# A quarter of the softmax sums of six blocks moves from TensorE and GpSimd to an accumulating DMA

## Chip, cores and metric

The kernel runs on all 8 cores of one Trainium2 chip, one image of the batch on each, with no exchange between cores. The metric is the device time of the slowest core in microseconds (us): 892.6 us is the median of three runs (891.25 to 892.63).

## What is computed

Four layers follow one another on an image of 64 channels and 64x64 pixels (N = 4096). Layers 0, 1 and 3 hold an attention of every pixel over every pixel; layer 2 is a pair of binarised 3x3 convolutions.

```python
# layer 0: q, k, v are 1x1 convolutions to 32 channels of the quantised x
z = softmax(einsum('bqc,bck->bqk', q, k), axis=-1)
z = einsum('bqk,bkc->bqc', z, v)
...
# layer 1: softmax of a similarity exp(-|q - k|^2 / (2 sigma^2)), values of 64 channels
# layer 3:
scores = einsum('bkn,bkm->bnm', f, g)
beta = softmax(scores, axis=1)
out = gamma[0] * einsum('bcn,bnm->bcm', h, beta) + xf
```

A softmax is computed here as exponentials, their product with the values, and their sums over the keys (the denominators), by which the product is divided at the end of a block. The change is about who makes these sums.

## The kernel before

**Blocks, chunks, slots.** The queries of a layer are cut into 4 blocks of 1024 (`BLOCKS`), the keys into 32 chunks of 128 (`CHUNKS`). One step is one chunk of keys against one block of queries: 128 steps a layer. The program is written out slot by slot, and in each slot each engine does a fixed list of things; semaphores alone hold the engines together.

**One step of layer 0 or 3.** TensorE makes the scores, 128 keys by 1024 queries (`score`, L993). ScalarE takes their exponential into one of six buffers `probs` (`PBUF = 6`; L832 in layer 0, in layer 3 two halves at L827). Two slots later TensorE weighs the values with them (`weigh_quarters` L1018 in layer 0, `weigh` L1035 in layers 1 and 3). TensorE also makes, for the next block, the maxima of the scores (L1119, some two matmuls a slot), which VectorE reduces (L1187); two or three banks of PSUM go round for them.

**The sums.** Each chunk's `probs` (128x1024, fp32, 512 KB) must be added up over the 32 chunks of a block, by one of three ways which tables choose. `TENSOR_CHUNKS`: TensorE multiplies the chunk with ones, right behind the product with the values (L1018 `ps_o<-probs,ones` in layer 0, `add_up` L1048 `ps_d<-probs,ones` in layers 1 and 3). `VECTOR_CHUNKS`: VectorE adds it to `sum_v` (L1430); in layers 0 and 3 only the last block has such chunks. `POOL_CHUNKS`: all others; GpSimd adds them to `sum_p` (`pool_part_of_sums`, L661), one slot after the exponential (`POOL_LAG = 1`). At a block's end TensorE multiplies `sum_p`, and `sum_v` if there is one, with ones as well. There are two buffers of each sum, for even and odd blocks.

**Who waits.** TensorE, ScalarE, VectorE and GpSimd each work in order. Before ScalarE writes a `probs` buffer again it waits in `free_probs` for the readers of the chunk of six steps ago: for TensorE's product and for the engine that added it up. GpSimd's other duties stand in the same order: quantising in layers 0 (`quantise_weighted` L606 to L599, `quantise_end`), the parts of maxima and norms (L638 to L622). The DMAs of the kernel before are all issued by SyncE: inputs, placing of q and k, outputs.

The change touches the tables, `free_probs`, `weigh_quarters`, `denominators`, `vector_part_of_sums`, and GpSimd's loop over slots.

Of the kernel before, what the change touches and what calls it, by code (L numbers as in the profile page):

```python
# [34 lines left out]
D = 32  # L35
# [39 lines left out]
def chunks_where(taken):  # L75
# [3 lines left out]
TENSOR_CHUNKS = {0: [chunks_where(lambda c: c % 3 == 2 or c >= CHUNKS - 3)]  # L79
                 + [[3, 4, 7, 10, 11, 14, 17, 20, 23, 26, 28, 30, 31]] * (BLOCKS - 2)  # L80
# [3 lines left out]
                 3: [chunks_where(lambda c: c >= 9 and c % 2 or c == CHUNKS - 2)] * (BLOCKS - 1)  # L84
# [5 lines left out]
POOL_CHUNKS = {L: [[c for c in range(CHUNKS) if c not in VECTOR_CHUNKS[L][j] and c not in TENSOR_CHUNKS[L][j]]  # L90
# [3 lines left out]
def vector_sums(L, j):  # L94

    return sum(max(len(chunks) - 1, 0) for chunks in VECTOR_CHUNKS[L][:j])

# [216 lines left out]
def program(nc, a_x, a_wall, a_fq, a_conv, a_convn, a_vec, a_cst, out):  # L314
    ctx = ExitStack()
    with ctx:
# [157 lines left out]
        pool_sum = sems("pool_sum")  # L474

# [97 lines left out]
        def _(pool):  # L573
# [88 lines left out]

            for n in range(KEYS_STEP):
                start_with(n)
# [11 lines left out]
            for slot in range(SLOTS):  # L676
# [6 lines left out]
                for L in LAYERS:  # L683
                    before = attention_step(slot, POOL_LAG[L])
                    if before and before[0] == L:
                        pool_part_of_sums(*before)
# [9 lines left out]
        def _(act):  # L696
# [86 lines left out]
            def free_probs(L, g):  # L783

                n = LAYERS.index(L) * STEPS + g - PBUF
                if n < 0:
                    return
                user, o = LAYERS[n // STEPS], n % STEPS
                act.wait_ge(pv_done[user], o + 1)
                j, c = o // CHUNKS, o % CHUNKS  # L790
                if c in VECTOR_CHUNKS[user][j]:
                    act.wait_ge(vector_sum[user], vector_sums(user, j) + max(VECTOR_CHUNKS[user][j].index(c), 1))
                elif c in POOL_CHUNKS[user][j]:
                    act.wait_ge(pool_sum[user], pool_sums(user, j) + max(POOL_CHUNKS[user][j].index(c), 1))

# [50 lines left out]
        def _(pe):  # L846
# [155 lines left out]
            def weigh_quarters(j, c, p):  # L1002
# [6 lines left out]
                if last:  # L1009
# [3 lines left out]
                    if VECTOR_CHUNKS[0][j]:  # L1013
                        pe.wait_ge(vector_sum[0], vector_sums(0, j + 1))
                        work.append((ones[:, 0:D], sum_v[j % 2], width))
                for n, (left, right, col) in enumerate(work):
# [35 lines left out]
            def denominators(L, j):  # L1052
# [4 lines left out]
                if VECTOR_CHUNKS[L][j]:  # L1057
                    pe.wait_ge(vector_sum[L], vector_sums(L, j + 1))
                    add_up(sum_v[j % 2], not begun, False)
# [109 lines left out]
        def _(dve):  # L1169
# [246 lines left out]
            def vector_part_of_sums(L, g):  # L1416
# [8 lines left out]
                elif L:  # L1425
# [146 lines left out]
```

## Time and profile before

| | |
|---|---|
| median of 3 runs | 892.6 us (891.25 to 892.63) |
| profiled execution | 890.85 us; its slowest core, core 2, spans 888.9 us |
| spans of the 8 cores | 877.5 to 888.9 us |
| busy on core 2 | TensorE 800.9 us (90%), GpSimd 603.5 (68%), ScalarE 598.3 (67%), VectorE 520.0 (58%) |
| first exponentials of layer 0, layer 3 | 66.7 us, 657.6 us from the start |
| DMA | 7.51 MB over the span, idle after the inputs but for small moves |

The busy share of an engine is an average over stages with different limits, so stretches are read by themselves: a block of layer 0 or 3 runs from the exponential of its chunk 0 to that of the next block's chunk 0, 50 to 66 us. TensorE's matmuls are pipelined: how much later the next group starts on the chain of waits tells a group's cost there, and not the 380 to 640 ns that one matmul takes from end to end. The granted clock of TensorE is given as a share of 2.4 GHz.

### The profile page before, as it was taken

The page shows a single profiled execution, that of the slowest core. Times are in us where ns is not written, and L with a number is a line of the kernel's source. Part 1 is how long each engine was busy: PE and PEld are TensorE (multiplying, and loading weights), DVE is VectorE, ACT ScalarE, POOL GpSimd, SP SyncE. Part 2 cuts the span into 40 slices and gives each one's busy share as a digit, 9 for nine tenths or more (in the row PEclk, how much of TensorE's full clock was granted, in tenths as well). Part 3 has the DMA queues.
Part 4 walks back from the last instruction along what each step waited for, and adds up shares of the span by engine and source line. Part 5 has one row for each costly group of instructions (what it writes and reads, how often), then busy time and mean ns, then how long its engine had stood idle before and what let it go on. Part 6 is the DMA issues. An engine that isn't in the chain of part 4 may idle for free.

```text
span 888.9 us, 13337 instructions; the slowest of 8 cores (877.5 to 888.9 us)
## 1 busy us (share of the span) xinstructions
PE 800.9 (90%) x5128; PEld 227.9 (26%) x5128; DVE 520.0 (58%) x742; ACT 598.3 (67%) x738; POOL 603.5 (68%) x355
## 2 busy tenths in 40 slices
PE   4879999999997979899999999866989999999996
PEld 1232333333332222122121222241222222222221
DVE  6757868767733733119730030285768778788397
ACT  2555555565584778899999999445646656666673
POOL 8506859959867748569979899500029768597595
PEclk9788999999998999899999999987559999999999
DMA  4100000000000000000000000000000000000000
GB/s 129 44 11 2 1 1 1 19 1 1 20 1 1 20 1 18 1 1 1 1 1 0 1 1 1 1 1 1 0 1 1 1 1 13 1 13 1 1 13 12
DMA packets 6111, 7.51 MB, mean 8 GB/s; under 512 B 1824, under 2 KB 4512, under 8 KB 6048
## 3 DMA queue, kind: packets, MB, share of 16 engines
q1 hardware_dynamic: 6048, 6.67, 2.8%
q8 instruction: 40, 0.66, 0.3%
q14 instruction: 23, 0.19, 0.1%
HBM read 2.86 MB, written 1.05 MB: 4 GB/s over the span
## 4 chain that ended last, share of the span: by engine, by line
PE 62%; DVE 13%; ACT 10%; issue 8%; POOL 5%; DMA 0%; ACTq 0%; DVEq 0%; SPq 0%; POOLq 0%
PE ps_o L1035 19%; PE ps_s L993 10%; PE ps_m L1119 8%; PE ps_o L1018 8%; PE ps_d L1048 5%; ACT probs L802 4%; DVE sum_v L1430 3%; POOL sum_p L661 2%; ACT sim L822 2%; DVE maxes L1187 2%; PE ps_s L1119 1%; PE ps_d L1072 1%; PE ps_d L894 1%; PE ps_s L1095 1%; PE ps_s L1096 1%
## 5 line engine op out<-in xcount | busy, mean ns | idle before, releaser
L661 POOL TENSOR_TENSOR sum_p<-sum_p,probs 128x1024 f32<-128x1024 f32 x199 | 487.0, 2447 | 66.3 <-ACT probs L832 20.7
L1035 PE MATMUL ps_o<-probs,values 128*64 128x512 f32 x1024 | 279.6, 624 | 15.0 <-ACT probs L802 10.7
L1187 DVE TENSOR_REDUCE maxes<-ps_m 128x1 f32<-128x512 f32 x318 | 210.7, 687 | 70.2 <-PE ps_m L1119 61.7
L832 ACT ACTIVATE probs<-ps_s 128x1024 f32<-128x1024 f32 x128 | 130.4, 1024 | 100.2 <-PE ps_s L993 96.0
L827 ACT ACTIVATE probs<-ps_s 128x512 f32<-128x512 f32 x256 | 138.3, 597 | 83.3 <-PE ps_s L993 66.9
L993 PE MATMUL ps_s<-q,k 128*128 128x512 f16 x512 | 160.1, 395 | 4.8 <-ACT k L698 3.0
L822 ACT ACTIVATE sim<-ps_s 128x1024 f32<-128x1024 f32 x128 | 130.6, 1094 | 9.7 <-PE ps_s L993 9.5
L802 ACT ACTIVATE probs<-sim 128x2048 f32<-128x2048 f32 x64 | 126.8, 1982 | 2.0 <-POOL sum_p L661 1.9
L1119 PE MATMUL ps_m<-k,q 96*128 96x512 f16 (+1 forms) x318 | 113.7, 398 | 7.1 <-ACT q L812 3.6
L1018 PE MATMUL ps_o<-probs,values 128*32 128x256 f32 x1024 | 84.7, 402 | 0.5 <-ACT unnorm L698 0.5
L570 DVE COPY unnorm<-ps_o 128x512 f32<-128x512 f32 x4 | 2.8, 692 | 136.6 <-PE ps_d L1048 136.6
L1430 DVE TENSOR_TENSOR sum_v<-sum_v,probs 128x1024 f32<-128x1024 f32 x32 | 72.1, 2254 | 13.4 <-ACT probs L832 6.6
L1035 PEld LDWEIGHTS ps_o<-probs,values 128*64 128x64 f32 x1024 | 51.3, 136 | 104.3 <-issue 59.8
L661 POOL TENSOR_TENSOR sum_p<-probs 128x1024 f32<-128x1024 f32 x12 | 29.3, 2438 | 71.1 <-ACT probs L832 27.4
L638 POOL TENSOR_SCALAR own<-own 128x8 f32<-128x8 f32 x8 | 1.6, 196 | 110.3 <-DVE own L1284 110.3
L993 PEld LDWEIGHTS ps_s<-q,k 128*128 128x128 f16 x512 | 36.5, 99 | 120.5 <-issue 58.8
L993 PE MATMUL ps_s<-k,q 32*128 32x512 f16 x256 | 52.8, 390 | 1.6 <-ACT probs L827 1.6
L1187 DVE TENSOR_REDUCE maxes<-ps_s 128x1 f32<-128x512 f32 x66 | 45.2, 685 | 15.2 <-PE ps_m L1119 9.9
L1119 PEld LDWEIGHTS ps_m<-k,q 96*128 96x128 f16 (+1 forms) x318 | 27.6, 95 | 101.2 <-DVE maxes L1187 78.3
L1048 PE MATMUL ps_d<-probs,ones 128*32 128x256 f32 x624 | 50.3, 394 | 0.0
L1182 DVE CUSTOM_DVE_ANT_0 sim<-ps_s,sim 128x512 f32<-128x512 f32 x44 | 30.1, 691 | 11.3 <-ACT sim L781 9.4
L781 ACT ACTIVATE sim<-ps_s 128x512 f32<-128x512 f32 x44 | 26.2, 597 | 12.9 <-PE ps_s L1101 7.6
(203 smaller groups left out, 715.1 us busy)
## 6 DMA issues: line engine op xcount, KB each, us to landing
xin<-in_x SPq DMA_DIRECT2D x4, 256.0 KB, 7.5
out<-x SPq DMA_DIRECT2D x4, 256.0 KB, 2.0
q<-high SPq DMA_DIRECT2D x28, 32.0 KB, 1.9
k<-high SPq DMA_DIRECT2D x28, 32.0 KB, 1.8
x<-in_convn SPq DMA_DIRECT2D x1, 576.0 KB, 9.7
q<-low SPq DMA_DIRECT2D x14, 32.0 KB, 1.9
k<-low SPq DMA_DIRECT2D x14, 32.0 KB, 1.8
wall<-in_wall SPq DMA_DIRECT2D x1, 416.0 KB, 6.1
```

The lines of the kernel that those rows point to most:

```text
L661: tt(total[:, :], other, probs_of(L, g), ALU.add).then_inc(pool_sum[L], 1)
L802: act.activation(probs[:, to:to + 2, :], sim[:, at:at + 2, :], ACT.Exp).then_inc(probs_ready[1], 1)
L822: act.activation(sim[:, g % 4, :], s_tile(g), ACT.Exp).then_inc(sim_ready, 1)
L827: act.activation(probs_of(L, g)[:, bank(t)], landing(score_bank(L, g, t)), ACT.Exp)\
L832: act.activation(probs_of(L, g), s_tile(g), ACT.Exp).then_inc(probs_ready[L], 1)
L993: mm = pe.matmul(ps_s[:, at, :], keys, queries, start=True, stop=True)
L1018: mm = pe.matmul(ps_o[D * a:D * (a + 1), col:col + width], left, right[:, a * width:(a + 1) * width], start=(c == 0 and n == 0), stop=(las ...
L1035: mm = pe.matmul(ps_o[half(t), :], values[L][:, c, :], probs_of(L, g)[:, bank(t)], start=(c == 0), stop=(c == CHUNKS - 1))
L1048: mm = pe.matmul(ps_d[D * a:D * (a + 1), 0:width], ones[:, 0:D], part[:, a * width:(a + 1) * width], start=start, stop=stop)
L1119: pe.matmul(landing(at), left, right, start=True, stop=True).then_inc(max_ready[L], 1)
L1187: dve.tensor_reduce(maxes[:, at:at + 1], landing(max_bank(L, i)), AX.X, ALU.max).then_inc(max_taken[L], 1)
L1430: tt(total, other, probs_of(L, g), ALU.add).then_inc(vector_sum[L], 1)
```

## The change

Chunks 3, 7, 11, 15, 19, 23 and 27 of blocks 0, 1 and 2 of layers 0 and 3 (`QUEUE_CHUNKS`, 7 in each of 6 blocks, 42 in all) go a fourth way: GpSimd issues a DMA from `probs` to `sum_v`, a plain copy for the first of a block and one that accumulates (`accum_op=ALU.add`) for the other six. Before each accumulating one GpSimd waits until the one before it has landed. `TENSOR_CHUNKS` loses chunks: layer 0 has 8, 7, 7, 7 in its blocks where it had 12, 13, 13, 7; layer 3 has 8, 8, 8, 3 where it had 13, 13, 13, 3. `sum_v` costs one product with ones at the end of each of the six blocks. GpSimd adds fewer chunks: layer 0 has 17, 18, 18, 10 on its list where it had 20, 19, 19, 10, layer 3 has 17, 17, 17, 15 where it had 19, 19, 19, 15. Layer 1 and the last block of layers 0 and 3 keep their tables.

```diff
--- before.py
+++ after.py
@@ -76,24 +76,33 @@
     return [c for c in range(CHUNKS) if taken(c)]
 
 
-TENSOR_CHUNKS = {0: [chunks_where(lambda c: c % 3 == 2 or c >= CHUNKS - 3)]
-                 + [[3, 4, 7, 10, 11, 14, 17, 20, 23, 26, 28, 30, 31]] * (BLOCKS - 2)
+TENSOR_CHUNKS = {0: [[5, 8, 14, 17, 20, 25, 30, 31]]
+                 + [[4, 10, 14, 20, 25, 30, 31]] * (BLOCKS - 2)
                  + [[5, 7, 11, 13, 27, 30, 31]],
                  1: [chunks_where(lambda c: c >= 10 and c % 3 == 2 or c >= CHUNKS - 2)]
                  + [chunks_where(lambda c: c >= 10 and c % 3 == 1 or c >= CHUNKS - 2)] * (BLOCKS - 1),
-                 3: [chunks_where(lambda c: c >= 9 and c % 2 or c == CHUNKS - 2)] * (BLOCKS - 1)
+                 3: [[9, 13, 17, 21, 25, 29, 30, 31]] * (BLOCKS - 1)
                  + [chunks_where(lambda c: c >= CHUNKS - 3)]}
 
 VECTOR_CHUNKS = {0: [[]] * (BLOCKS - 1) + [chunks_where(lambda c: c % 2 == 0 and c < CHUNKS - 2)],
                  1: [[0, 2, 3, 5, 6, 7, 8, 15, 16]] + [[]] * (BLOCKS - 1),
                  3: [[]] * (BLOCKS - 1) + [chunks_where(lambda c: c % 2 and c < CHUNKS - 3)]}
-POOL_CHUNKS = {L: [[c for c in range(CHUNKS) if c not in VECTOR_CHUNKS[L][j] and c not in TENSOR_CHUNKS[L][j]]
+
+QUEUE_CHUNKS = {L: [chunks_where(lambda c: L != 1 and j < BLOCKS - 1 and c % 4 == 3 and c < CHUNKS - 4) for j in range(BLOCKS)]
+                for L in LAYERS}
+POOL_CHUNKS = {L: [[c for c in range(CHUNKS)
+                    if c not in VECTOR_CHUNKS[L][j] and c not in TENSOR_CHUNKS[L][j] and c not in QUEUE_CHUNKS[L][j]]
                    for j in range(BLOCKS)] for L in LAYERS}
 
 
 def vector_sums(L, j):
 
     return sum(max(len(chunks) - 1, 0) for chunks in VECTOR_CHUNKS[L][:j])
+
+
+def queue_sums(L, j):
+
+    return 16 * sum(len(chunks) for chunks in QUEUE_CHUNKS[L][:j])
 
 
 def pool_sums(L, j):
@@ -472,6 +481,7 @@
         pv_done = sems("pv_done")
         vector_sum = sems("vector_sum")
         pool_sum = sems("pool_sum")
+        queue_sum = sems("queue_sum", (0, 3))
 
         unnorm_ready = sems("unnorm_ready")
         den_ready = sems("den_ready", (1, 3))
@@ -660,6 +670,26 @@
                 other = probs_of(L, j * CHUNKS + chunks[0]) if n == 1 else total[:, :]
                 tt(total[:, :], other, probs_of(L, g), ALU.add).then_inc(pool_sum[L], 1)
 
+            def queue_part_of_sums(L, g):
+
+                j, c = g // CHUNKS, g % CHUNKS
+                if c not in QUEUE_CHUNKS[L][j]:
+                    return
+                n = QUEUE_CHUNKS[L][j].index(c)
+                two_before = block_before(L, j, 2)
+                if n == 0 and two_before:
+
+                    pool.wait_ge(*sums_read(*two_before))
+                if n:
+
+                    pool.wait_ge(queue_sum[L], queue_sums(L, j) + 16 * n)
+                pool.wait_ge(*probs_done(L, g))
+                total = sum_v[j % 2][:, :]
+                if n == 0:
+                    pool.dma_start(total, probs_of(L, g)).then_inc(queue_sum[L], 16)
+                else:
+                    pool.dma_start(total, probs_of(L, g), accum_op=ALU.add).then_inc(queue_sum[L], 16)
+
             for n in range(KEYS_STEP):
                 start_with(n)
             pool.wait_ge(sizes_ready, 1)
@@ -683,6 +713,7 @@
                 for L in LAYERS:
                     before = attention_step(slot, POOL_LAG[L])
                     if before and before[0] == L:
+                        queue_part_of_sums(*before)
                         pool_part_of_sums(*before)
                 for kind, *of in TASKS[slot - 1] if slot else ():
                     if kind == "zq":
@@ -790,6 +821,8 @@
                 j, c = o // CHUNKS, o % CHUNKS
                 if c in VECTOR_CHUNKS[user][j]:
                     act.wait_ge(vector_sum[user], vector_sums(user, j) + max(VECTOR_CHUNKS[user][j].index(c), 1))
+                elif c in QUEUE_CHUNKS[user][j]:
+                    act.wait_ge(queue_sum[user], queue_sums(user, j) + 16 * (QUEUE_CHUNKS[user][j].index(c) + 1))
                 elif c in POOL_CHUNKS[user][j]:
                     act.wait_ge(pool_sum[user], pool_sums(user, j) + max(POOL_CHUNKS[user][j].index(c), 1))
 
@@ -1013,6 +1046,9 @@
                     if VECTOR_CHUNKS[0][j]:
                         pe.wait_ge(vector_sum[0], vector_sums(0, j + 1))
                         work.append((ones[:, 0:D], sum_v[j % 2], width))
+                    if QUEUE_CHUNKS[0][j]:
+                        pe.wait_ge(queue_sum[0], queue_sums(0, j + 1))
+                        work.append((ones[:, 0:D], sum_v[j % 2], width))
                 for n, (left, right, col) in enumerate(work):
                     for a in range(4):
                         mm = pe.matmul(ps_o[D * a:D * (a + 1), col:col + width], left, right[:, a * width:(a + 1) * width],
@@ -1056,6 +1092,10 @@
                     into(SPARE)
                 if VECTOR_CHUNKS[L][j]:
                     pe.wait_ge(vector_sum[L], vector_sums(L, j + 1))
+                    add_up(sum_v[j % 2], not begun, False)
+                    begun = True
+                if QUEUE_CHUNKS[L][j]:
+                    pe.wait_ge(queue_sum[L], queue_sums(L, j + 1))
                     add_up(sum_v[j % 2], not begun, False)
                     begun = True
                 pe.wait_ge(pool_sum[L], pool_sums(L, j + 1))
@@ -1422,7 +1462,7 @@
                 total = sum_v[j % 2][:, :]
                 if n > 1:
                     dve.wait_ge(vector_sum[L], vector_sums(L, j) + n - 1)
-                elif L:
+                else:
 
                     dve.wait_ge(*sums_read(*block_before(L, j, 2)))
                 dve.wait_ge(*probs_done(L, g))
```

TensorE in layer 3, a block past its chunk 9 (L993 scores, L1035 product with the values, L1048 product with ones, L1119 maxima). Before:

```order
L993 MATMUL ps_s<-k,q 128x512 x2
L1119 MATMUL ps_s<-k,q 128x512
L1035 MATMUL ps_o<-probs,values 64x512 x2
L1119 MATMUL ps_m<-k,q 128x512
L993 MATMUL ps_s<-k,q 128x512 x2
L1119 MATMUL ps_m<-k,q 128x512
L1035 MATMUL ps_o<-probs,values 64x512 x2
L1048 MATMUL ps_d<-probs,ones 32x256 x4
L1119 MATMUL ps_s<-k,q 128x512
```

And of the change, a stretch between two chunks with a product with ones (the same lines are L1026, L1071, L1084 and L1159):

```order
L1071 MATMUL ps_o<-probs,values 64x512 x2
L1084 MATMUL ps_d<-probs,ones 32x256 x4
L1159 MATMUL ps_s<-k,q 128x512
L1159 MATMUL ps_m<-k,q 128x512
L1026 MATMUL ps_s<-k,q 128x512 x2
L1159 MATMUL ps_m<-k,q 128x512
L1071 MATMUL ps_o<-probs,values 64x512 x2
L1159 MATMUL ps_s<-k,q 128x512
L1026 MATMUL ps_s<-k,q 128x512 x2
L1159 MATMUL ps_m<-k,q 128x512
L1071 MATMUL ps_o<-probs,values 64x512 x2
L1159 MATMUL ps_m<-k,q 128x512
```

Every second chunk had its product with ones, now every fourth has; nothing else of TensorE's order moves there.

GpSimd in the same place, from the end of one block of layer 3 to that of the next. Before:

```order
L661 TENSOR_TENSOR sum_p<-probs 128x1024
L661 TENSOR_TENSOR sum_p<-sum_p,probs 128x1024 x16
L638 TENSOR_SCALAR own<-own 128x8
L620 CAST own_parts<-own 128x8
L622 TENSOR_TENSOR own_parts<-own,own_parts 128x8
L661 TENSOR_TENSOR sum_p<-sum_p,probs 128x1024
```

And of the change:

```order
L671 TENSOR_TENSOR sum_p<-probs 128x1024
L671 TENSOR_TENSOR sum_p<-sum_p,probs 128x1024
L689 DMA sum_v<-probs 128x1024
L671 TENSOR_TENSOR sum_p<-sum_p,probs 128x1024 x3
...
L691 DMA sum_v<-probs 128x1024
L671 TENSOR_TENSOR sum_p<-sum_p,probs 128x1024 x2
L691 DMA sum_v<-probs 128x1024
L671 TENSOR_TENSOR sum_p<-sum_p,probs 128x1024 x2
```

Between two DMAs GpSimd has two adds of its own in most of the block, and a DMA, with its wait for the landing of the last, stands ahead of the adds behind it.

## Rows read from the trace of the kernel before

**Rows 1.** The page of core 2: busy time by engine; clock granted to TensorE, in 40 slices.

```profile
PE 800.9 (90%) x5128; PEld 227.9 (26%) x5128; DVE 520.0 (58%) x742; ACT 598.3 (67%) x738; POOL 603.5 (68%) x355
...
PEclk9788999999998999899999999987559999999999
```

**Rows 2.** Windows from chunk 3's to chunk 27's exponential: the six blocks, layer 0 first.

```profile
core 2: us, PE busy (x) PEld busy (x) DVE busy (x) ACT busy (x) POOL busy (x), PEclk, DMA share, GB/s
73.88:117.05 43.17, 42.76 (x358) 13.79 (x357) 34.81 (x53) 24.57 (x25) 37.34 (x16) 1.00 0.00 1
135.60:182.28 46.68, 46.20 (x386) 16.49 (x385) 36.26 (x57) 26.31 (x29) 42.53 (x27) 1.00 0.04 10
201.44:248.10 46.66, 46.19 (x386) 16.48 (x385) 36.11 (x56) 27.38 (x32) 42.38 (x27) 1.00 0.04 10
665.04:704.96 39.92, 39.88 (x269) 9.76 (x267) 32.85 (x52) 26.82 (x50) 33.28 (x15) 1.00 0.01 1
721.07:762.39 41.32, 39.73 (x273) 9.23 (x270) 34.60 (x52) 26.06 (x49) 35.76 (x16) 1.00 0.02 7
778.45:819.76 41.31, 39.74 (x273) 9.23 (x270) 34.59 (x52) 26.07 (x49) 35.73 (x16) 1.00 0.02 7
sum 259.06, PE 254.50 PEld 74.97 DVE 209.23 ACT 157.21 POOL 227.02; mean PE 42.42 PEld 12.49 DVE 34.87 ACT 26.20 POOL 37.84
```

**Rows 3.** The chain of waits in layer 0, block 2: start, us on the chain, what.

```profile
220.61 1.00 PE ps_o L1018 x16
...
222.58 0.57 PE ps_o L1018 x8
```

**Rows 4.** The chain of waits in layer 3, block 1.

```profile
745.43 1.01 PE ps_o L1035 x4
746.44 0.57 PE ps_d L1048 x8
747.01 0.32 PE ps_m L1119
747.33 0.01 PE ps_s L993 x2
```

**Rows 5.** Groups of instructions by line and form, whole span: busy us, mean ns, idle before.

```profile
L1018 PE MATMUL ps_o<-probs,ones 128*32 128x256 f32 x360 | 29.1, 395 | 0.0
...
L1048 PE MATMUL ps_d<-probs,ones 128*32 128x256 f32 x624 | 50.3, 394 | 0.0
```

**Rows 6.** Windows again: all of block 1 of layer 0 and of layer 3.

```profile
129.37:195.05 65.68, 63.53 (x537) 22.46 (x537) 46.98 (x73) 36.12 (x39) 52.71 (x39) 0.97 0.03 7
...
715.16:772.54 57.38, 54.48 (x387) 12.95 (x386) 45.47 (x70) 35.23 (x65) 43.33 (x21) 1.00 0.02 6
```

**Rows 7.** Timeline of GpSimd in four places: start, us, instruction, merged repeats.

```profile
142.72 9.65 POOL L661 TENSOR_TENSOR sum_p<-sum_p,probs 128x1024 f32<-128x1024 f32 x4
152.35 0.70 POOL L595 TENSOR_SCALAR t<-x,vec 128x512 f32<-128x512 f32 x1
...
755.61 2.36 POOL L661 TENSOR_TENSOR sum_p<-sum_p,probs 128x1024 f32<-128x1024 f32 x1 [1.28 <-ACT probs L827]
...
843.72 19.19 POOL L661 TENSOR_TENSOR sum_p<-sum_p,probs 128x1024 f32<-128x1024 f32 x6
```

**Rows 8.** Waits by who waited for whom, whole span: total us, times, longest.

```profile
POOL sum_p L661 <- ACT probs L832: 48.1, 21, 8.2
...
ACT probs L827 <- POOL sum_p L661: 8.3, 8, 1.2
```

**Rows 9.** DMA issues: KB each, median us from issue to landing.

```profile
out<-x SPq DMA_DIRECT2D x4, 256.0 KB, 2.0
q<-high SPq DMA_DIRECT2D x28, 32.0 KB, 1.9
...
x<-in_convn SPq DMA_DIRECT2D x1, 576.0 KB, 9.7
```

**Rows 10.** A window that holds one 256 KB store and no other DMA.

```profile
790.90:793.00 2.10, 1.25 (x8) 0.39 (x8) 2.08 (x4) 1.14 (x3) 2.10 (x1) 1.00 0.33 125
```

**Rows 11.** Group of VectorE's reductions, whole span.

```profile
L1187 DVE TENSOR_REDUCE maxes<-ps_m 128x1 f32<-128x512 f32 x318 | 210.7, 687 | 70.2 <-PE ps_m L1119 61.7 <-PE ps_s L1119 6.9
```

## Prediction, made before the changed kernel ran

> **What bounds the kernel now.** I read the page first, for the engines' shares and the clock [rows 1]. TensorE is busy nine tenths of the span and no other engine more than seven, but the share says nothing of a stage, and the change only touches six blocks of it. So I cut those out: windows from the exponential of chunk 3 to that of chunk 27, which is just the stretch in which the seven DMAs of a block will be issued [rows 2]. TensorE is busy 254.5 of 259.1 us there, at its full clock (1.00, the 2.4 GHz level) in all six. VectorE has 209.2, GpSimd 227.0, ScalarE 157.2. TensorE is the bound, and a product taken from it should shorten the block by what it takes on the chain.
>
> The chain of waits gives that price. In layer 0 a slot with a product with ones holds 1.00 us at L1018, one without it 0.57: 0.43 us each [rows 3]. In layer 3 the product is a piece of its own, 0.57 us at L1048 [rows 4]. The mean of one matmul, 395 ns, is not the price, since eight records make one product and run into each other; the groups serve to count: 360 / 8 = 45 products of chunks in layer 0 and 624 / 8 = 78 in layers 1 and 3 [rows 5], which is what the tables give.
>
> The waits show the others' room. GpSimd waited 48 us in layer 0 for exponentials, and ScalarE waited for GpSimd's adds 8.3 us in layer 3 [rows 8]. GpSimd is thus mostly fed late, but in places it is already what ScalarE waits for. In all of block 1 it is busy 52.7 of 65.7 us in layer 0 and 43.3 of 57.4 in layer 3 [rows 6].
>
> **What the change takes off TensorE.** Layer 0: products of chunks fall by 4, 6 and 6 in its first three blocks, and each block gets one for `sum_v`, so 3 + 5 + 5 = 13 fewer, at 0.43: 5.6 us. Layer 3: 5 fewer and one more in three blocks, 12 at 0.57: 6.8 us. Together **12.4 us**. All but a few lie inside the windows of rows 2, where nothing else is at its bound: 12.0 of it shortens them, from 259.1 to 247.1 us.
>
> **VectorE** keeps its work. In layer 3 it is busy 34.6 us of a window of 41.3 [rows 2], which becomes 41.3 - 4 x 0.57 = 39.0: near, not over. Three maxima in a slot take it 3 x 0.69 = 2.1 us [rows 11], more than TensorE's slot of about 1.33 us without the product (1.01 + 0.32, rows 4); until now the product of every second chunk covered such slots. I take 0.3 us a block for it, 1 us in all. The new wait of VectorE at layer 0's last block is for products two blocks back, long done: nothing.
>
> **GpSimd** loses 11 adds of 2.4 us [rows 7] and gets 42 DMAs to issue. No row of this trace shows GpSimd issuing one. Call the time that it holds the engine g. Below, nothing; above, an add that sweeps the same 128x1024, 2.4 us [rows 7]. I take 1.0 us, nearer to the 0.70 us of a small sweep [rows 7] than to the add. Block 1 of layer 0 then has 52.7 - 2.4 + 7.0 = 57.3 us of work in about 63.5 us. Inside its window it is tighter: of 15 adds there some 14 stay, so 42.5 - 2.4 + 7.0 = 47.1 us against 46.7 - 2.2 = 44.5. GpSimd falls 2.6 us behind. The six buffers hide that in the middle of a block (a chunk is written over more than 9 us after its exponential), but at the end TensorE waits for `sum_p`, and chunks 28 and 29 are now both GpSimd's. I take 1 us at the end of blocks 1 and 2 of layer 0, 2 us in all. In layer 3 the window has 35.8 - 4.8 + 7.0 = 38.0 in 39.0: nothing.
>
> Here a page weighs against my figure. The Trainium skill ("DMA: Bandwidth & Descriptors", Anatomy of one DMA) calls the writing of descriptors "small, variable"; by it the 2 us at the ends of blocks vanish and the result would be 881. The trace cannot say.
>
> **The DMA itself**, from the end of the issue to its landing, sits on a chain of its own: each waits for the one before. A 256 KB store kept the 16 DMA engines busy 0.33 x 2.1 = 0.69 us [rows 10] and landed 2.0 us after its issue, so 1.3 us are fixed; a 32 KB move inside SBUF takes 1.9 [rows 9]. 512 KB are 1.4 us of engine time; an accumulate must also read what it adds to, so I count the time twice, 2.8 us. That makes 1.3 to 1.9 + 2.8 = 4.1 to 4.7 us, and with g = 1.0 a DMA needs **Q = 5.1 to 5.7 us** from issue to landing. Bounds: 2.7 us (one pass, g nothing), and 9.7 us, the slowest large transfer of the trace [rows 9], which had company.
>
> Q is paid only if it is longer than four slots, since the DMAs stand four chunks apart. With TensorE as the bound four slots will take (41.3 - 2.3) / 6 = 6.5 us in layer 3 and 7.4 us in layer 0 [rows 2]. Q = 5.7 stays under both. ScalarE writes the buffer again six steps on, later still. The SP queue's moves share the DMA engines, at a share of 0.04 at most [rows 2]: nothing. So the DMA costs nothing, its cover being the four slots; without it, see the first rival. In layer 3 GpSimd stands relieved of chunks 3 and 7, where ScalarE waited for it, which may return a little; I take nothing for it.
>
> **Sum:** -12.4 + 1 + 2 = -9.4 us. The profiled execution took 890.85 us around a span of 888.9, so it becomes 881.4; it lies 1.75 us under the median of 892.6, from which the forecast is **883.2, say 883 us**. With the small costs at nothing it is 880, with them doubled 886.
>
> **Rival 1, slower: the chain of DMAs becomes the bound.** There are 36 accumulating DMAs, each four chunks behind the last. Once Q is over the four slots, GpSimd stands before its `wait_ge`, the adds behind it are late, `free_probs` holds ScalarE, and TensorE gets no exponentials. The 36 intervals then take 36 Q instead of the 259.1 us of now: it decides at Q = 7.2 on the whole, and in layer 3 the gain already goes from 6.5 on. Q = 7.5 gives 270, 10.9 us more: 904. Q = 8 gives 288: 922. For it: my doubling is a guess, and one transfer of 9.7 us stands in the rows. Against: that one came from a crowd of loads, while lone transfers are quick. Chance 0.20, with Q near 7 (no difference) another 0.03.
>
> **Rival 2: GpSimd becomes the bound by issuing.** At g = 1.5 layer 0's windows want 50.6 us in 44.5, the six buffers hide about half of that, and I lose 4 to 5 us: 888. At g = 2.0 each of its blocks 1 and 2 wants 64.3 us in 63.5 with its stalls not even counted, the whole gain goes, and it is 893 to 903. For it: the windows of rows 2 are 91% full now. Against: eleven adds leave. Chance 0.13, of which 0.04 slower and 0.02 no difference.
>
> **Rival 3: VectorE keeps GpSimd from issuing.** Where both engines add from SBUF, GpSimd's add takes 19.19 / 6 = 3.2 us instead of 2.4 [rows 7], so they share a way. In the six blocks VectorE reduces out of PSUM, and beside that the adds stay at 9.65 / 4 = 2.4 [rows 7]. If issuing were held by each reduction, g would grow by up to 0.69, which is the case g = 1.7 of rival 2: about 888 to 893. The Trainium skill ("SBUF — State Buffer", Who interferes with whom) says that descriptor generation waits only for VectorE's two-port modes, which a reduction never enters; rows 7 agree as far as adds go. Chance 0.03, mostly still faster.
>
> **Rival 4: the products leave, the end stays.** If VectorE's maxima or the hand-over at block ends took the freed time, it would be 891 to 893. Windows with TensorE 98% busy speak against it. Chance 0.03.
>
> **Chances.** The forecast has 0.58. About 0.2% (1.8 us) is what a measurement of this kernel can tell from no change. Faster by more: 0.58 and 0.10 from rivals 2 and 3, 0.68. Within it: 0.08. Slower: 0.24. For the range: from 879 (small costs at nothing, and a little back in layer 3) up to 904, which takes in rivals 2 to 4 and the first third of rival 1; left out are Q over 7.5 (0.14) and surprises. The likeliest case's own range is 879 to 886.
>
> **What would show it.** Right: windows from chunk 3 to chunk 27 of about 42, 44.5, 44.5, 38, 39 and 39 us, TensorE still over 95% busy at clock 1.00 in them; DMAs landing 4 to 5 us after GpSimd is done with the issue; no wait of GpSimd for a landing; GpSimd's issue near 1 us; a wait of TensorE for GpSimd of about 1 us at the ends of blocks 1 and 2 of layer 0. Wrong: chunk 3 to chunk 27 at 6 Q in every block, GpSimd idle before its DMAs (rival 1); GpSimd at 100% with ScalarE waiting for `sum_p` (rival 2); issues that vary with VectorE's work (rival 3); equal blocks with TensorE idle (rival 4).

## The result and the profile after

The changed kernel takes 877.7 us (median of 4 runs, 877.6 to 882.0) where the kernel before took 892.3 on the same chip: a ratio of 0.9853, 95% interval [0.9829, 0.9876]. It is faster by 14.6 us; the forecast was 9.6.

The profiled execution of the change is the longest of its four, 882.03 us, through one core. The spans of the cores (from the first to the last instruction) show it:

```profile
core 2: 874.1 us, clock 0.946
core 3: 880.2 us, clock 0.935
core 4: 873.9 us, clock 0.946
```

The other five lie between 870.6 and 874.8 us. So I read core 2 here, which is also the core whose rows stand above; its span fell from 888.9 to 874.1 us, 14.8 us less. For sizes I give the median over the eight cores, whose span went from 884.8 to 874.0, 10.8 us less.

The windows from chunk 3's to chunk 27's exponential, which answer to [rows 2]:

```profile
core 2: us, PE busy (x) PEld busy (x) DVE busy (x) ACT busy (x) POOL busy (x), PEclk, DMA share, GB/s
73.35:115.22 41.87, 41.53 (x334) 13.01 (x333) 34.90 (x54) 24.58 (x25) 32.51 (x19) 1.00 0.37 76
132.22:176.85 44.63, 44.09 (x346) 15.21 (x345) 36.15 (x57) 26.21 (x30) 43.19 (x31) 1.00 0.36 76
194.49:239.11 44.62, 44.10 (x346) 15.22 (x345) 36.02 (x56) 27.28 (x31) 42.81 (x31) 1.00 0.36 76
654.16:692.03 37.87, 37.80 (x239) 9.32 (x239) 32.98 (x53) 26.82 (x50) 33.70 (x19) 1.00 0.41 84
707.31:747.88 40.57, 38.06 (x251) 9.04 (x250) 35.70 (x53) 26.05 (x48) 35.94 (x20) 1.00 0.39 85
763.21:805.31 42.10, 39.60 (x251) 9.19 (x250) 35.70 (x53) 26.06 (x49) 35.91 (x20) 0.96 0.38 82
```

Four of the six came out as forecast (42, 44.5, 44.5 and 38 us), with TensorE 99% busy in them. The last two did not: 40.57 and 42.10 where 39 stood, TensorE idle for 2.5 us in each, and in the last the granted clock is under full.

The DMAs, by the group of issues (KB each, median us from issue to landing) and by GpSimd's timeline:

```profile
sum_v<-probs POOLq DMA_DIRECT2D x42, 512.0 KB, 4.6
```

```profile
144.06 0.89 POOL L691 DMA_DIRECT2D sum_v<-probs  x1
```

An accumulating DMA holds GpSimd for 0.88 us and lands 4.6 us after its issue began (forecast: 1.0, and Q = 5.1 to 5.7). The plain copy at the start of each block holds it for 0.61 us and lands after 3.0. Almost nobody waits for a landing: on core 2 two waits in the whole span end with one, 0.6 us of GpSimd's and 0.4 of ScalarE's.

Block lengths by the median core tell the rest (a block runs from its first exponential to the next block's):

| us | L0 b0 | b1 | b2 | b3 | L1 b0 | L1 b3 to L3 | L3 b0 | b1 | b2 |
|---|---|---|---|---|---|---|---|---|---|
| before | 61.4 | 65.7 | 61.1 | 60.9 | 70.4 | 148.5 | 57.6 | 57.4 | 56.1 |
| after | 59.5 | 62.0 | 59.1 | 64.9 | 69.4 | 147.3 | 54.7 | 55.9 | 56.1 |
| after less before | -1.9 | -3.7 | -2.0 | +4.0 | -1.0 | -1.2 | -2.9 | -1.5 | 0.0 |

What isn't listed agrees within 0.4 us. The windows make 7.4 us of the gain, the starts and ends of blocks the rest. Three entries need a cause of their own: block 3 of layer 0, whose tables are unchanged and which yet grew by 4.0; layer 3's block 2, which gained nothing; and layer 0's block 1, which gained 1.6 us more than its window did.

**Layer 0, start of block 3.** GpSimd's timeline and the chain of waits there:

```profile
243.01 0.90 POOL L691 DMA_DIRECT2D sum_v<-probs  x1 [0.24 <-issue]
243.67 0.94 POOL L640 TENSOR_SCALAR norm<-norms,vec 128x8 f32<-128x8 f32 x2
...
245.60 4.78 POOL L671 TENSOR_TENSOR sum_p<-sum_p,probs 128x1024 f32<-128x1024 f32 x2
```

```profile
249.15 1.03 ACT probs L865
250.19 0.29 issue
250.48 3.59 PE ps_o L1054 x32
```

GpSimd begins its last two adds, of chunks 28 and 29, at 245.60 and ends them at 250.4. TensorE's last products of the block begin at 250.48, right then: before them it waits in `weigh_quarters` for `sum_p`, and it had stood still for 2.2 us. (The chain names an exponential that ended at 250.18, but these products need none later than chunk 31's, over by 246.4.) They run at half clock:

```profile
250.00:254.00 4.00, 3.52 (x33) 1.61 (x34) 0.00 (x0) 0.18 (x1) 0.38 (x1) 0.57 0.02 4
248.00:250.00 2.00, 0.29 (x2) 0.00 (x0) 0.00 (x0) 1.95 (x3) 1.96 (x1) 1.00 0.00 0
```

TensorE was busy 0.29 of 2 us, and then the granted clock is 0.57, near the 1.2 GHz level. The 32 matmuls take 3.59 us on the chain; at full clock they take 1.91 (experiment 7). All eight cores of the change have this stretch from about 250 us on, and none had it before.

The 4.0 us of the table is not its price, though. Before, block 3 had two kinds of cores, by how often the clock fell later in the block. Here are the whole of it on core 1 and on core 2 of the kernel before (us, busy times of TensorE, its weight loads, VectorE, ScalarE and GpSimd, granted clock):

```profile
255.76:316.16 60.40, 50.11 (x486) 16.67 (x478) 30.18 (x22) 40.87 (x48) 43.06 (x28) 0.97 0.03 8
256.12:320.19 64.07, 54.33 (x486) 17.23 (x478) 30.75 (x22) 41.09 (x48) 42.42 (x28) 0.89 0.03 7
```

Cores 0, 2 and 5 took 64.1 us, the other five 60.3 to 61.0, and the median falls among the five. The three long ones were also the three slowest cores of the chip. On core 2 block 3 went from 64.1 to 65.2 us, only 1.1 more.

**Layer 3, blocks 1 and 2.** VectorE adds a finished block's result to x during the next block. Its multiply-add for block 1, of the change, and then one for block 0 of the kernel before:

```profile
774.49 2.48 DVE L1452 SCALAR_TENSOR_TENSOR x<-zt,vec,x 128x512 f32<-128x512 f32 x1
```

```profile
731.92 1.61 DVE L1412 SCALAR_TENSOR_TENSOR x<-zt,vec,x 128x512 f32<-128x512 f32 x1
```

It takes 2.48 us, not 1.61, and GpSimd is adding beside it. Of the change and then of the kernel before:

```profile
773.15 0.87 POOL L691 DMA_DIRECT2D sum_v<-probs  x1
773.92 2.49 POOL L671 TENSOR_TENSOR sum_p<-sum_p,probs 128x1024 f32<-128x1024 f32 x1
776.58 2.59 POOL L671 TENSOR_TENSOR sum_p<-sum_p,probs 128x1024 f32<-128x1024 f32 x1 [0.17 <-ACT probs L860]
```

```profile
730.62 2.35 POOL L661 TENSOR_TENSOR sum_p<-sum_p,probs 128x1024 f32<-128x1024 f32 x1
```

The multiply-add starts 0.57 us after the add at 773.92 began and ends 0.56 us after it is over. Before, it started 1.30 us after its add and also ended 0.56 us behind it. TensorE waits for VectorE's maxima behind it, and the chain continues:

```profile
777.00 1.30 DVE maxes L1227 x2
778.30 0.05 issue
778.35 0.38 PE ps_s L1159
778.73 1.15 PE ps_o L1071 x4
779.88 1.01 PE ps_d L1084 x8
```

```profile
780.00:783.00 3.00, 3.00 (x16) 0.42 (x11) 1.37 (x3) 1.09 (x2) 0.97 (x2) 0.52 0.59 113
```

The product with ones takes 1.01 us where [rows 4] has 0.57, at a granted clock of 0.52. In block 1 the multiply-add is as long, but the clock stays up.

**Layer 0, blocks 0 and 1.** The kernel before had such a stretch at the end of either block (block 1 begins at 129.37 and ends at 195.05). Before:

```profile
122.00:126.00 4.00, 2.73 (x21) 1.02 (x20) 1.38 (x2) 1.71 (x2) 2.55 (x2) 0.86 0.00 0
126.00:130.00 4.00, 3.86 (x31) 1.19 (x33) 2.03 (x4) 1.65 (x2) 0.00 (x0) 0.72 0.00 0
...
190.00:194.00 4.00, 4.00 (x26) 0.93 (x18) 1.63 (x4) 1.02 (x1) 1.38 (x1) 0.61 0.01 2
```

Six of its cores have them; of the change's, only core 7 has one, at the end of block 0. The two without them before (3 and 7) need 64.2 us for block 1 and not 65.7, and against these the gain is 2.2 us, that of the window.

### The profile page after: what moved, and what is told of

Read it like the earlier page. It is cut to its first block, busy times and chain, and to the rows that moved or that the text cites. A ratio compares the mean times of both kernels' runs of the same rounds, so it can differ in the third digit from the quotient of the medians.

```text
span 880.2 us, 12998 instructions; the slowest of 8 cores (870.6 to 880.2 us)
## 1 busy us (share of the span) xinstructions
PE 786.6 (89%) x4928; PEld 223.4 (25%) x4928; DVE 522.1 (59%) x742; ACT 598.4 (68%) x738; POOL 612.5 (70%) x386
## 4 chain that ended last, share of the span: by engine, by line
PE 57%; DVE 14%; ACT 11%; issue 10%; POOL 7%; DMA 0%; ACTq 0%; DVEq 0%; SPq 0%; POOLq 0%
PE ps_o L1071 18%; PE ps_s L1026 9%; PE ps_m L1159 8%; PE ps_o L1054 7%; POOL sum_p L671 5%; ACT probs L835 4%; PE ps_d L1084 4%; DVE sum_v L1470 3%; ACT sim L855 2%; DVE maxes L1227 2%; PE ps_s L1159 1%; ACT probs L865 1%; PE ps_d L927 1%; PE ps_s L1135 1%; PE ps_s L1136 1%
## 5 line engine op out<-in xcount | busy, mean ns | idle before, releaser
L671 POOL TENSOR_TENSOR sum_p<-sum_p,probs 128x1024 f32<-128x1024 f32 x188 | 466.6, 2482 | 56.4 <-ACT probs L865 18.0
L1071 PE MATMUL ps_o<-probs,values 128*64 128x512 f32 x1024 | 280.4, 626 | 15.0 <-ACT probs L835 10.8
L1026 PE MATMUL ps_s<-q,k 128*128 128x512 f16 x512 | 159.0, 393 | 4.8 <-ACT k L729 3.0
L1159 PE MATMUL ps_m<-k,q 96*128 96x512 f16 (+1 forms) x318 | 112.9, 398 | 8.7 <-DVE maxes L1227 4.1
L1470 DVE TENSOR_TENSOR sum_v<-sum_v,probs 128x1024 f32<-128x1024 f32 x32 | 71.5, 2234 | 12.4 <-ACT probs L835 6.3
L1071 PEld LDWEIGHTS ps_o<-probs,values 128*64 128x64 f32 x1024 | 51.4, 136 | 103.9 <-issue 58.1
L671 POOL TENSOR_TENSOR sum_p<-probs 128x1024 f32<-128x1024 f32 x12 | 29.3, 2439 | 59.3 <-ACT probs L860 22.0
L1026 PEld LDWEIGHTS ps_s<-q,k 128*128 128x128 f16 x512 | 36.3, 98 | 120.0 <-issue 58.3
L1159 PEld LDWEIGHTS ps_m<-k,q 96*128 96x128 f16 (+1 forms) x318 | 27.4, 94 | 107.7 <-DVE maxes L1227 87.6
L1026 PE MATMUL ps_s<-k,q 32*128 32x512 f16 x256 | 53.0, 391 | 1.6 <-ACT probs L860 1.6
L1084 PE MATMUL ps_d<-probs,ones 128*32 128x256 f32 x504 | 41.1, 399 | 0.0
```

Source lines behind the costliest of these rows:

```text
L671: tt(total[:, :], other, probs_of(L, g), ALU.add).then_inc(pool_sum[L], 1)
L1026: mm = pe.matmul(ps_s[:, at, :], keys, queries, start=True, stop=True)
L1071: mm = pe.matmul(ps_o[half(t), :], values[L][:, c, :], probs_of(L, g)[:, bank(t)], start=(c == 0), stop=(c == CHUNKS - 1))
L1084: mm = pe.matmul(ps_d[D * a:D * (a + 1), 0:width], ones[:, 0:D], part[:, a * width:(a + 1) * width], start=start, stop=stop)
L1159: pe.matmul(landing(at), left, right, start=True, stop=True).then_inc(max_ready[L], 1)
L1470: tt(total, other, probs_of(L, g), ALU.add).then_inc(vector_sum[L], 1)
```

## Experiments

Edits are shown against the changed kernel. Blocks and windows are medians over the cores; ratios are against the kernel before, run beside each version on the same chip.

**1 and 2. One layer at a time.** e1_layer0 gives layer 3 its old table and no queue, e2_layer3 the same for layer 0. The edit of e1_layer0:

```diff
-                 3: [[9, 13, 17, 21, 25, 29, 30, 31]] * (BLOCKS - 1)
+                 3: [chunks_where(lambda c: c >= 9 and c % 2 or c == CHUNKS - 2)] * (BLOCKS - 1)
...
-QUEUE_CHUNKS = {L: [chunks_where(lambda c: L != 1 and j < BLOCKS - 1 and c % 4 == 3 and c < CHUNKS - 4) for j in range(BLOCKS)]
+QUEUE_CHUNKS = {L: [chunks_where(lambda c: L == 0 and j < BLOCKS - 1 and c % 4 == 3 and c < CHUNKS - 4) for j in range(BLOCKS)]
```

> The change in layer 0 alone; layer 3 has its old table and no DMA. Theory: each layer gains by itself. Layer 0's three blocks shorten by 1.9 + 3.7 + 2.0 = 7.6 us on the median core, of which 5.6 us are products and the rest a half-clock stretch at the end of blocks 0 and 1 that falls away; the wait of TensorE for GpSimd at the start of block 3 gives up to 4 us of it back. I expect 885 to 888 us, layer 3's blocks at 57.6, 57.4 and 56.1 us as before. Rival (the parts help one another, for instance through the clock that layer 0 leaves behind): layer 3's blocks change too, by over 0.5 us.

> The change in layer 3 alone. Theory: its blocks come out at 54.7, 55.9 and 56.1 us as in the changed kernel, 4.4 us less than before, and layer 0 as before: 887 to 889 us. Block 2 gains nothing because VectorE's division (the multiply-add into x) takes 2.5 us in place of 1.6 beside an add of GpSimd and TensorE's clock then halves for 3.4 us. If the missing 2.3 us of block 2 came from layer 0's DMAs or from anything ahead of layer 3, block 2 would be at 54 us here.

Measured: 885.4 us, ratio 0.9916 [0.9888, 0.9944], and 887.6 us, 0.9948 [0.9930, 0.9965]: 7.1 and 4.9 us less than before, 12.0 together, against 14.6 for both at once, a gap within the intervals. Both times are in the expected ranges, and each layer's windows are those of the whole change. e2_layer3 also shows the half-clock stretches at the ends of layer 0's blocks 0 and 1 on six cores, e1_layer0 on none: they go with layer 0's tables. And e2_layer3, with layer 0's old tables, has seven cores whose block 3 of layer 0 takes 64.1 to 64.3 us: how many cores have the long kind differs between the two.

**3. The same tables, nobody adds the 42 chunks.** e3_no_dma issues no DMA and uses `sum_p` again in place of `sum_v`, so that TensorE's work stays the same; nobody waits for a landing, and the denominators lack the 42 chunks.

```diff
-                        queue_part_of_sums(*before)
...
-                        pe.wait_ge(queue_sum[0], queue_sums(0, j + 1))
-                        work.append((ones[:, 0:D], sum_v[j % 2], width))
+                        work.append((ones[:, 0:D], sum_p[j % 2], width))
```

> The changed kernel without its 42 DMAs and without the waits for them: chunks 3, 7 to 27 of six blocks are left out of the denominators, and the product of sum_v with ones is made of sum_p instead, so TensorE's work is that of the change. Theory: the DMAs cost little, GpSimd's 0.88 us of issue each being what they cost: at the end of block 2 of layer 0 the wait for sum_p shrinks from about 4 us to 1 or less, and VectorE's division may meet another phase of GpSimd's adds. I expect 872 to 876 us, the windows from chunk 3 to 27 unchanged within 0.5 us except in layer 3's blocks 1 and 2. Rival (landing times hold ScalarE or TensorE back somewhere): windows shorter by 1 us or more in layer 0 as well, 870 us or less.

Measured: 874.3 us, 0.9798 [0.9780, 0.9816]. The DMAs, issue and all, cost 3.4 us. They show at one place: block 3 of layer 0 takes 59.5 us and not 64.9 (and block 2 58.5, not 59.1); the other blocks are within 0.2 us of the change's. That is 6.0 us; 1.2 of it is set off by a first exponential that comes later here, for which I have no cause. GpSimd still does chunks 28 and 29 last, but from 245.38 - 127.25 = 118.1 us after block 1's first exponential, where the change does so at 245.60 - 125.62 = 120.0, 1.9 us later. TensorE waits 1.3 us there and not 2.2, and its clock stays up:

```profile
250.00:254.00 4.00, 3.36 (x51) 1.83 (x52) 1.00 (x1) 2.55 (x3) 0.17 (x1) 1.00 0.00 0
```

Layer 3's two windows are 40.4 and 42.0 here as well: what went wrong there isn't the DMA's doing. Two cores (0 and 4) also split the loss of block 2. Their multiply-add is as long as the others' (2.33 us), but the clock stays up, and their window of block 2 is 1.5 us shorter, as on core 0:

```profile
759.69:800.12 40.43, 38.07 (x251) 9.05 (x250) 35.57 (x53) 26.05 (x49) 31.03 (x14) 1.00 0.02 7
```

**4. The chain of DMAs made longer.** In e4_relay SyncE waits for each landing in layer 3 and issues a 512 KB move between unused tables; GpSimd, ScalarE and TensorE wait for that one.

```diff
+                    sp.wait_ge(queue_sum[3], sent)
+                    sp.dma_start(tab[:, BLOCK:2 * BLOCK], tab[:, 0:BLOCK]).then_inc(relayed, 16)
...
-                    pool.wait_ge(queue_sum[L], queue_sums(L, j) + 16 * n)
+                    pool.wait_ge(*queue_landed(L, queue_sums(L, j) + 16 * n))
```

> In layer 3 each accumulating DMA is followed by a plain 512 KB DMA from SyncE inside a spare tile, and GpSimd, ScalarE and TensorE wait for that one in its place: the time from issue to (relayed) landing grows from 4.6 us to some 7.4 (4.6 + 1.3 fixed + 1.4 of data + 0.1 to 0.3), GpSimd's issue stays 0.88 us. Theory (the chain of DMAs becomes the bound once it is longer than four slots): the windows from chunk 3 to chunk 27 in layer 3 go from 37.9, 40.6 and 42.1 us to 6 x 7.5 = 45 us each, 14 us more in all, and the kernel to about 892 us. Rival (the six buffers of probs hide it, only the landing of each chunk by itself matters): windows grow by less than 2 us each, 878 to 884 us.

Measured: 904.8 us, 1.0143 [1.0118, 1.0168]. The windows are 46.0, 47.4 and 45.7 us, and the waits name the chain (us in total, times, longest):

```profile
tab<-tab SPq DMA_DIRECT2D x21, 512.0 KB, 2.9
```

```profile
POOL sum_v L709 <- DMA tab<-tab: 29.9, 13, 4.0
ACT probs L878 <- DMA tab<-tab: 25.7, 12, 4.2
```

4.6 + 2.9 = 7.5 us by six gives 45.0. So rival 1 is how a longer chain would act, and the change has its Q well below it. But it costs twice what I expected (27 us over the change, not 14), since ScalarE also waits for chunk 27's and block ends take up what is late: the blocks are 65.1, 64.1 and 61.7 us, where 54.7, 55.9 and 56.1 stood.

**5. The issue made longer.** e5_issue puts a memset of an unused table before each DMA on GpSimd.

```diff
+                step.do(pool.memset(tab[:, 0:BLOCK], 0.0))
```

> Ahead of each of the 42 DMAs GpSimd clears 128x1024 of a spare tile, about 0.9 us, and waits for it: its cost of a DMA doubles to 1.8 us, while the time from issue to landing stays 4.6 us. Theory (GpSimd's time is free in the middle of a block and costs at the ends, and in layer 0 more than in layer 3): the windows of layer 0's blocks 1 and 2 grow by 1 to 3 us each, the wait at the start of its block 3 by up to 3 us, layer 3 by at most 1 us a block: 883 to 889 us. Rival (there is room for it everywhere but at that one wait): windows unchanged within 0.3 us, 880 us or less.

```profile
L687 POOL MEMSET tab<- 128x1024 f32 x42 | 40.0, 952 | 2.7 <-ACT probs L861 1.8
```

Measured: 904.7 us, 1.0142 [1.0114, 1.0170], 27 us over the change for 42 x 0.95 = 40.0 us on GpSimd; I had expected 5 to 11. Layer 0's blocks 1 and 2 grew by 8.9 and 8.3 us, more than their seven memsets (6.7 us), and layer 3's blocks by 4.3, 2.3 and 1.6, where I had at most 1. GpSimd is busy 55.9 of 62.1 us in block 1 of the change; 62.8 us of work no longer fit there. A second part of the price is in ScalarE's waits of that block:

```profile
ACT probs L866 <- DMA sum_v<-probs: 6.3, 4, 2.1
```

In the same block of the change there is no such wait. (The clock has a part too, which this experiment doesn't separate: 0.93 over the block, where the change has 1.00.) A late GpSimd issues late, and the 4.6 us of the DMA come on top before the buffer is free; an add of its own frees it after 2.4. My rival 2 had only the adds' lateness.

**6. Layer 3's first product one chunk earlier.** e6_chunk8 gives chunk 8 to TensorE and chunk 9 to GpSimd, which puts GpSimd's adds elsewhere against VectorE's multiply-add. No work is added or removed.

```diff
-                 3: [[9, 13, 17, 21, 25, 29, 30, 31]] * (BLOCKS - 1)
+                 3: [[8, 13, 17, 21, 25, 29, 30, 31]] * (BLOCKS - 1)
```

> In layer 3 chunk 8 in place of chunk 9 is TensorE's; chunk 9 is GpSimd's. All counts stay. Theory: at VectorE's division GpSimd then has no add running, so VectorE's multiply-add into x takes 0.75 us in place of 2.5, TensorE does not stand still and keeps its full clock in block 2. I expect block 1 to go from 55.9 to about 54.5 us, block 2 from 56.1 to 53.5 or less, and 873 to 875.5 us for the kernel. Rival (the lost time of block 2 has another cause, such as VectorE's maxima catching up): blocks unchanged within 0.3 us though the multiply-add is short.

VectorE's and GpSimd's timelines at the same place:

```profile
771.65 0.75 DVE L1452 SCALAR_TENSOR_TENSOR x<-zt,vec,x 128x512 f32<-128x512 f32 x1
```

```profile
770.29 0.88 POOL L691 DMA_DIRECT2D sum_v<-probs  x1
772.38 4.79 POOL L671 TENSOR_TENSOR sum_p<-sum_p,probs 128x1024 f32<-128x1024 f32 x2 [1.22 <-ACT probs L860]
```

and the two windows:

```profile
706.65:745.04 38.39, 37.62 (x251) 8.96 (x250) 34.06 (x53) 26.05 (x49) 35.71 (x20) 1.00 0.41 89
760.36:798.75 38.39, 37.62 (x251) 8.96 (x250) 34.06 (x53) 26.05 (x48) 35.63 (x20) 1.00 0.42 90
```

Measured: 872.1 us, 0.9790 [0.9759, 0.9820]. Without an add under way the multiply-add takes 0.75 us, the clock stays at 1.00, and the windows are 38.4 us each, 2.2 and 3.7 less. Blocks 1 and 2 fall to 53.7 and 52.4, somewhat further than the 54.5 and 53.5 expected. This version beats both kernels.

**7 and 8. The end of layer 0's block 2.** e7_end gives chunk 29 of block 2 back to TensorE (8 products there, not 7); e8_both does that and experiment 6 together.

```diff
-                 + [[4, 10, 14, 20, 25, 30, 31]] * (BLOCKS - 2)
+                 + [[4, 10, 14, 20, 25, 30, 31], [4, 10, 14, 20, 25, 29, 30, 31]]
```

> In block 2 of layer 0 chunk 29 goes from GpSimd to TensorE: one product with ones more, one add less at the very end. Theory: GpSimd's last add ends 2.4 us earlier, so the stretch from layer 0's block 3 to layer 1 (64.9 us) shortens by about 2 us or, if the halved clock there falls away too, by 3 to 4: 874 to 876 us. Rival (layer 0's block 3 has its own chain through GpSimd's quantising that absorbs it): no change, 877.5 us.

> Both edits together, e6_chunk8 and e7_end. Theory: they lie in different layers and add up: 870 to 873 us, faster than the changed kernel (877.7) by 5 to 7 us. Rival: one of the two does nothing, 873.5 us or more.

Measured: 877.9 us, 0.9844 [0.9820, 0.9868], and 872.7 us, 0.9787 [0.9768, 0.9806]: no different from the change and from experiment 6. So the expectation of experiment 7 missed, and experiment 8 is in its range by experiment 6 alone; the two do not add up. Yet block 3 of layer 0 fell from 64.9 to 59.3 us on the median core, as the cause above wants. And at full clock the 32 last products take:

```profile
246.60 1.91 PE ps_o L1054 x32
```

Two things took it back. First, layer 1's block 0 and the stretch from its block 3 to layer 3 grew, 69.4 to 70.4 and 147.3 to 148.7 us. These come together on a core, as 69.3 with 147.2 or as 70.4 with 148.7 (few exceptions), and the granted clock goes with them. Layer 1's block 0 on cores 0 and 2 of the change:

```profile
309.85:380.30 70.45, 61.78 (x290) 14.85 (x290) 15.55 (x15) 64.36 (x61) 45.25 (x31) 0.93 0.03 7
312.05:381.20 69.15, 60.46 (x290) 14.66 (x290) 15.54 (x15) 64.39 (x60) 45.31 (x31) 0.95 0.03 7
```

The short pair has five cores in the change and all in experiment 3, the long pair five here. Second, the gain isn't on every core, while the time is that of the slowest:

```profile
core 1: 866.2 us, clock 0.949
core 2: 866.9 us, clock 0.947
core 3: 875.3 us, clock 0.938
core 4: 876.3 us, clock 0.936
```

On cores 3, 4 and 7 block 3 takes 63 us and not 59: the clock no longer falls at its start, but falls later in the block. Where the clock is halved differs from core to core, though all run the same program; no run shows what decides it. One end made better doesn't free all eight.

**9. GpSimd adds them.** e9_pool_all keeps TensorE's smaller tables and lets GpSimd add the 42 chunks.

```diff
-QUEUE_CHUNKS = {L: [chunks_where(lambda c: L != 1 and j < BLOCKS - 1 and c % 4 == 3 and c < CHUNKS - 4) for j in range(BLOCKS)]
+QUEUE_CHUNKS = {L: [chunks_where(lambda c: L > 3 and j < BLOCKS - 1 and c % 4 == 3 and c < CHUNKS - 4) for j in range(BLOCKS)]
```

> The smaller tables of TensorE stay as in the change, but the 42 chunks of the DMAs go to GpSimd's own adds (no chunk on the queue). Everything is still computed. Theory (the products can only leave because the DMA engines do the adding; GpSimd has no room for it): GpSimd then adds 25 chunks in blocks 1 and 2 of layer 0, that is 24 adds of 2.4 us and some 9.5 us of other work = 67 us in a block that took 62.0, and in layer 3 24 chunks, 23 x 2.4 = 55.2 us in 55.9. Inside the windows from chunk 3 to chunk 27 some 19 adds of 2.4 us = 45.6 us, against 44.6 in layer 0 and 37.9 to 42.1 in layer 3. Blocks of layer 0 some 3 to 7 us longer than after the change, of layer 3 some 5 to 9: 25 to 45 us in all, 903 to 923. Rival A (it is the fewer products alone that bring the gain, whoever adds): the time stays near that of the kernel without the additions, 874 to 880, windows as after the change. Rival B (GpSimd's adds also hold VectorE's multiply-add in each block, so blocks grow by more than GpSimd's own work): over 923.

Windows that hold all of block 1 of layer 0 and of layer 3:

```profile
125.78:198.05 72.27, 63.05 (x489) 21.39 (x489) 46.81 (x73) 36.14 (x40) 67.17 (x46) 0.93 0.03 7
729.79:791.57 61.78, 54.42 (x347) 12.82 (x346) 45.57 (x70) 35.12 (x65) 55.01 (x26) 0.94 0.02 5
```

Measured: 917.7 us, 1.0284 [1.0264, 1.0304]. GpSimd has the 67.2 and 55.0 us that were worked out, and the blocks need 72.2 and 61.8. In layer 3 the windows from chunk 3 to chunk 27 are 38.7, 40.1 and 40.1 us and don't show it, which I had wrong: GpSimd's lateness is held by the buffers and paid at the block's end. Removing products from TensorE is worth nothing if GpSimd has to add the chunks instead; it takes the DMA engines' adding to make it a gain.

## Why the prediction was right, and where it was off

- **Products on TensorE, 12.4 us: right in price, only partly paid out.** In the windows without a disturbance the gain is 1.3, 2.1, 2.1 and 2.1 us, forecast 1.2, 2.2, 2.2 and 1.9; that is 0.43 us for each of 3, 5 and 5 products in layer 0 and 0.52 for each of 4 in layer 3. Layer 3's blocks 1 and 2 were to give 2.3 us each and gave 0.8 and -0.8, 4.6 us less. A part of this was a miscount: the product of `sum_v` of the block before falls into these windows, so three products leave them and not four, 1.7 us each.
- **VectorE, 1 us: mis-sized, and for another reason.** I priced maxima that come too thick. What took the rest was one multiply-add a block, which stood behind an add of GpSimd (experiment 6: 2.2 and 3.7 us), with the clock falling in one of the two blocks, 1.5 us of the 3.7. Experiment 6 gives back more than was lost, since the kernel before already had the multiply-add at 1.61 us and not 0.75. It isn't the maxima: with chunk 8 they stand as thick, and the windows are 38.4 us.
- **GpSimd at the ends of blocks 1 and 2 of layer 0, 2 us: the place right for one of the two, mis-sized.** Block 1's end lost nothing. Block 2's made block 3 5.4 us longer (64.9 against 59.5 in experiment 3), where I had 1: TensorE waits 2.2 us and not 1.3, the first products run at half clock (3.59 - 1.91 = 1.7 us), and the clock falls more often later in the block. Against the kernel before it is 4.0 on the median core and 1.1 on core 2. The road to it was off as well: I had GpSimd at 47.1 us of work in a window of 44.5, with 14 of 15 adds left; it is busy 43.2 of 44.6, with 13. So the lateness did not build up in the window; it shows at the last two adds.
- **GpSimd's issue, 0.88 us, and the chain, Q = 4.6: right,** both a little under the forecast of 1.0 and 5.1 to 5.7. From the end of the issue it is 3.7 us, under the 4 to 5 that I gave as a sign. The engine time counted twice holds: a DMA share of 0.36 over 44.6 us is 16 us for six moves, 2.7 each. The Trainium skill ("DMA: Bandwidth & Descriptors", Anatomy of one DMA) calls the writing of descriptors "small, variable"; it is 0.88 us here, and experiment 5 shows that about as much again is far from free.
- **Missing from the sum: the kernel before loses time at the ends of layer 0's blocks 0 and 1 by TensorE's clock.** Its rows were there to be read: I had looked at the granted clock of the windows alone, where it is 1.00, and not between them. [Rows 6] give 0.97 for all of block 1. Without them the block has 1.5 us more to gain.
- **The rivals.** Neither chain nor issue decided it, but both would have sooner than I wrote: 7.5 us in layer 3 alone give 904.8, and 0.95 us more on GpSimd gives 904.7, which makes the issue time g 1.83, where I had 893 to 903 for 2.0. Rival 3 had VectorE holding GpSimd; here GpSimd holds VectorE. Rival 4, freed time eaten by VectorE or at a block's end, had 0.03, and in two windows and one block's end it is what happened.

The sum on core 2, the slowest core before: the windows 7.4 us less; the rest of layer 0's blocks 0 and 1, 3.7 less; its block 3, 1.1 more; layer 1, 2.6 less; the rest of layer 3's blocks, 2.5 less. That is 15.1 us, and the span has 14.8. On the median core the same pieces are 7.4, 2.2, 4.0 more, 2.2 and 2.4: 10.2 us, and the span has 10.8. The difference is in layer 0, where the slow cores of the kernel before had the clock fall more often, in block 3 above all. The time is that of the slowest core, so the 14.6 us measured are the gain of such a core, and the price of block 3 hardly shows in them.

So the forecast of 9.4 owes part of its nearness to luck. The price of the products was right, but the windows gave 7.4 us where the sum had 12.0, or 11.0 after its 1 us for VectorE. And on core 2 another 8.8 us came from layer 1, from the rest of layer 3's blocks and from that of layer 0's blocks 0 and 1, which the sum hadn't at all. Layer 1's part goes with the granted clock (0.95 over its block 0 on core 2, where it was 0.93). For the 2.4 us at the ends of layer 3's blocks I have no cause. Open is also what makes the clock fall on one core and not on another, and in one of layer 3's two blocks and not in the other.

## What to carry to other kernels

A DMA that accumulates can take sums from the engine that bounds a kernel, here at 0.88 us of GpSimd each, if two of them stand further apart than the time to a landing. Price such a change in quiet windows, but then look between them, at the granted clock, and at which instruction of one engine now lies beside which of the other: moving one chunk by one slot, at no cost, was worth 5.6 us, more than a third of the change. And where the slowest of eight cores decides, look at that core: one number can hide two kinds of cores, a loss on the median core may not be seen (block 3), nor a gain (experiment 7).

## What the runs showed of the hardware

- An accumulating move of 512 KB inside SBUF takes 4.6 us from GpSimd's issue, of which GpSimd is held for 0.88 us; a plain one takes 3.0 us from GpSimd (held for 0.61) and 2.9 from SyncE. It doesn't slow a compute engine: experiment 3's windows are the same within 0.2 us.
- VectorE's multiply-add with two inputs from SBUF takes 0.75 us alone and up to 2.48 us if an add of GpSimd has begun before it. It ended 0.56 us after that add whether it had started 0.57 or 1.30 us into it, as if it were kept until then. The Trainium skill ("SBUF — State Buffer", Who interferes with whom) says that a VectorE instruction with two SBUF inputs contends with one of GpSimd that reads SBUF; by that rule, the trace agrees, and the price can be 1.7 us and then a halved clock.
- TensorE's clock fell to about half after pauses: busy 0.29 of 2 us, then 0.57 granted; busy 2.73 of 4 us, then 0.72. The first of these made 32 matmuls 1.7 us longer. It isn't the pause alone: core 3 of the kernel before was also busy 2.73 of 4 us (120 to 124) and kept 1.00.
